# A displaced 5x5 Gaussian convolution on group-normalised data: order of GpSimd's work at the superblock border, idle products, first loads

**Profile.** How to read it: one execution, slowest core, us unless ns; L and a number is a source line. 1 busy time by engine, 2 the same in 40 slices (tenths; PEclk the granted TensorE clock), 3 DMA queues, 4 the chain that set the end, 5 groups by cost and what they waited for, 6 DMA issues and landing times.

```text
span 1166.0 us, 114171 instructions
## 1 busy us (share of the span) xinstructions
PE 1151.8 (99%) x50576; PEld 1125.5 (97%) x50576; DVE 953.2 (82%) x1373; ACT 785.5 (67%) x873; POOL 970.4 (83%) x1743
## 2 busy tenths in 40 slices
PE   9999999999999999999999999999999999999997
PEld 9899999999999999999999999999999999999997
DVE  8788888888888888888888888888888888888863
ACT  4676766667666676676767666676676766667664
POOL 7788888888888888888888888888888888888884
PEclk9999999999999999999999999999999999999999
DMA  8699999999999999999999999999999999999966
GB/s 273 237 383 382 364 355 369 359 358 358 349 360 356 355 361 352 359 355 357 355 354 358 353 357 358 352 359 356 353 356 353 358 350 363 359 347 362 353 212 211
DMA packets 409760, 402.93 MB, mean 346 GB/s; under 512 B 16528, under 2 KB 409744, under 8 KB 409744
## 3 DMA queue, kind: packets, MB, share of 16 engines
q1 hardware_dynamic: 204944, 201.41, 52.1%
q10 hardware_dynamic: 204800, 201.36, 50.0%
HBM read 201.38 MB, written 201.33 MB: 345 GB/s over the span
## 4 chain that ended last, share of the span: by engine, by line
PE 98%; issue 1%; POOL 0%; DVE 0%; DVEq 0%; POOLq 0%
PE ps L700 62%; PE ps L711 33%; PE ps L692 2%; PE ps L761 1%; DVE xin L513 0%; POOL var L308 0%; POOL rstd L310 0%; POOL ay L264 0%; POOL norm L326 0%; POOL ax L273 0%; DVE both L495 0%; POOL summands L286 0%; POOL spread L306 0%; POOL bias L312 0%; POOL inner L303 0%
## 5 line engine op out<-in xcount | busy, mean ns | idle before, releaser
L700 PE MATMUL ps<-ay,norm 32*128 32x128 f32 x24608 | 757.4, 275 | 1.0 <-DVEq L573 1.0
L700 PEld LDWEIGHTS ps<-ay,norm 32*128 32x128 f32 x24608 | 719.0, 187 | 9.7 <-ACTq L679 1.1
L485 DVE BATCH_NORM_STATS2 stats<-xin 128x6 f32<-128x512 f32 x768 | 488.7, 693 | 1.5 <-DMA xin<-in_x_dram 1.3
L624 ACT ACTIVATE y<-ps 128x1536 f32<-128x1536 f32 (+1 forms) x256 | 329.2, 1286 | 149.9 <-PE ps L700 149.7
L711 PE MATMUL ps<-ax,y 64*64 64x64 f32 x24576 | 392.1, 219 | 5.5 <-issue 5.4
L711 PEld LDWEIGHTS ps<-ax,y 64*64 64x64 f32 x24576 | 373.0, 135 | 22.6 <-issue 7.3
L326 POOL TENSOR_SCALAR norm<-xin,rstd,bias 128x768 f32<-128x768 f32 x256 | 296.5, 1159 | 104.3 <-PE ps L700 85.8
L513 DVE TENSOR_TENSOR xin<-ps,xin 128x1024 f32<-128x1024 f32 x256 | 313.2, 1224 | 82.9 <-PE ps L711 82.0
L613 ACT ACTIVATE norm<-xin,bias,rstd 128x768 f32<-128x768 f32 x256 | 263.0, 1027 | 168.6 <-DVE xin L513 82.5
L317 POOL TENSOR_TENSOR xin<-x,xin 128x512 f32<-128x512 f32 x256 | 321.0, 1276 | 7.6 <-ACT x L641 7.5
L641 ACT ACTIVATE x<-ps 128x512 f32<-128x512 f32 x256 | 150.5, 588 | 45.1 <-PE ps L711 45.0
(11 more groups left out here) (62 smaller groups left out, 273.4 us busy)
## 6 DMA issues: line engine op xcount, KB each, us to landing
xin<-in_x_dram SPq DMA_DIRECT2D x512, 384.0 KB, 6.9
out_dram<-xin ACTq DMA_DIRECT2D x512, 384.0 KB, 6.7
off<-in_L_conv_offset_dram SPq DMA_DIRECT2D x1, 48.0 KB, 3.2
```

Of the source, the lines that this page charges most:

```text
L485: nc.vector.bn_stats(stats[:, s // PAIR % RING, s % PAIR, n, :], xin[:, s].rearrange("p (g q) f -> p q f g", g=GROUPS)[:, n]).then_inc(bn_ ...
L624: nc.scalar.activation(y[:, v].rearrange("p k r a m -> p a (k r) m")[:, 0:lanes], ps[:, v, 0:lanes, 0:POS * P].rearrange("p a (n m) -> p a ...
L700: last = nc.tensor.matmul(ps[:, v, a, P * k:P * (k + 1)], norm[rows, v, r, P * k:P * (k + 1)], ay[rows, k, r, :], start=(r == 0), stop=(r ...
```

**Old kernel.**

| what | value |
| --- | --- |
| median of three executions | 1166.61 us (1166.39 to 1168.48) |
| the profiled execution: time, span | 1167.79 us, 1166.0 us |
| PE busy, mean granted clock | 1151.8 us (99%), 0.999 |
| DVE, ACT, POOL busy | 953.2, 785.5, 970.4 us |
| read and written | 201.38 MB and 201.33 MB, 345 GB/s over the span |

**Computes.**

```python
v = x.reshape(B, 32, 12, H, W)                    # group norm over 12 channels
g = ((v - mean(v)) / sqrt(var(v) + 1e-5)).reshape(x.shape)
off_round = round(offset); sub = offset - off_round
disp = shift(g, off_round)                        # whole pixels, zero outside
d = grid5x5 + sub
kernel = exp(-sum(d * d) / (2 * 0.5 ** 2)); kernel /= sum(kernel)
out = x + depthwise_conv_5x5(disp, kernel)        # padding 2
```

**Modification.** On GpSimd, before the loop, `make_summands(1, 1)` goes ahead of `column_matrices(0)`. At the border `add_third` of the even step goes ahead of `coefficients`, and `column_matrices` goes between `coefficients` and `add_third` of the odd step, where it had been last. `idle` is written by ScalarE as squares of `0.7317 * grid_i` once GpSimd's iotas are done, where VectorE had set it to 0.7; the first run of idle products has 4 passes, not 7, and the one ahead of the loop is gone. SyncE loads 12 steps ahead of its wait, not 10.

```diff
-FIRST = 10
+FIRST = 12
...
+            make_summands(1, 1, early=True)
             column_matrices(0)
-            make_summands(1, 1, early=True)
 
             make_summands(2, 2)
             coefficients(1, 1, early=True, used=False)
...
-                if s == STEPS - 1 and not tail:
+                border = s == STEPS - 1 and not tail
+                if border:
                     fill_rows(c + 1)
+                    add_third(t - 1, s - 1)
                 if s % PAIR == 1:
                     if not (tail and s // PAIR + LEAD >= STEPS // PAIR):
                         coefficients(p + LEAD, (s // PAIR + LEAD) % 2)
-                    add_third(t - 1, s - 1)
+                    if border:
+                        column_matrices(c + 1)
+                    if not border:
+                        add_third(t - 1, s - 1)
                     add_third(t, s)
-                if s == STEPS - 1 and not tail:
-                    column_matrices(c + 1)
...
-                dve.memset(idle[:], 0.7).then_inc(idle_made, 1)
...
+            act.wait_ge(consts, 2 * LANES)
+            nc.scalar.activation(idle[:], grid_i[:, 0:2, :].rearrange("p k w -> p (k w)"), ACT.Square,
+                                 scale=0.7317).then_inc(idle_made, 1)
             act.wait_ge(taps_sq, 1)
...
             pe.wait_ge(idle_made, 1)
-            idle_products(7, 1)
+            idle_products(4, 1)
             pe.wait_ge(filled, FILLS)
             pe.wait_ge(first_summands, 1)
             sum_stats(0)
...
             sum_stats(1)
-            idle_products(1, 0)
             with pe.Fori(1, TOTAL + 1, PAIR) as one:
```

**Estimate beforehand.** TensorE, busy for 99% of the span, was taken as the bound, so only its gaps could be gained. Terms of 6.7 + 1.0 + 0.9 = 8.6 us, less 0.6 us, gave 1158.6 us, range 1156.6 to 1163.0 us.

**Effect.** About level: a run takes 0.2% less time than it did.

| | before | changed |
| --- | --- | --- |
| median, 13 executions each | 1167.90 us (1166.14 to 1168.88) | 1165.25 us (1164.29 to 1166.67) |
| ratio, 95% interval | | 0.998 (0.9972 to 0.9989) |
| span of the profiled execution | 1166.0 us | 1163.4 us |
| PE busy | 1151.8 us | 1146.3 us |
| mean granted clock | 0.999 | 0.994 |

The kernel is 2.65 us faster, 0.2%, where 8 us had been forecast from 1166.61 us. The busy time of PE fell by 5.5 us, but 128 records of idle products are gone as well, so this number tells little; the stages have to be read one by one. The profiled execution of the changed kernel took 1165.29 us, close to the median.

The account below looks back on a forecast made before the run.

Parts of the forecast that it names:

- the start: Before and early in TensorE's loop: gains of 1.0 us and 0.9 us, with 0.6 us taken off.
- The border: At fifteen superblock borders: ScalarE no longer waits for GpSimd's third of the even step; 0.45 us each, 6.7 us.
- The idle pass: Ahead of TensorE's loop: without this pass the third pair's summands, ready at 24.73 us, are taken 1.0 us earlier.
- the sentence on a slower kernel: Start and borders: early loads, a falling clock or the later odd third could give 1172 us; slower by over 0.2%: 0.04.
- Twelve loads: At the start: loading two steps earlier removes VectorE's 1.35 us wait for step 11, which holds TensorE for 0.9 us.
- The gap of 1.56 us at 32.45 us: TensorE's unexplained gap, which may swallow part of the gain at the start; 0.6 us taken off for it.
- The first run of idle products: At the start: begins some 4 us later and should still end before the first summands at 12.8 us; no gain.

**Why the prediction was wrong.**

The forecast was 1158.6 us (1156.6 to 1163.0), measured were 1165.25 us. The direction was right; the gain was 2.65 us, with 8 us forecast. The main cause is the start: TensorE reaches the first border (the end of the first of 16 superblocks) 3.24 us later than before (100.41 against 97.17 us), because the change makes it stand there and its clock falls behind the stands, and this takes back over half of the 5.8 us that the borders give. The stands come from the idle products taken out ahead of the loop and from the two early loads. The prediction had a gain of 1.3 us at the start, 1.0 and 0.9 us less 0.6 us.

**The border: mechanism right, term mis-sized.** The prediction gave 0.45 us to each of 15 borders, 6.7 us, as ScalarE would no longer wait for GpSimd's third of the even step. The wait is gone. With the new order at the border and nothing else the kernel took 1162.80 us against 1167.73 us, 4.9 us less; the trace of the whole change has 5.8 us from the first border on, 0.39 us a border, and those of the other kernels with the new order have 5.2 to 6.0 us. The pair of steps at the border still takes 8.89 us and not the 8.77 us of an ordinary pair: ScalarE's `norm` starts 0.40 us after the copy ahead of it, behind the issue of two stores (103.98 us, 1.44 us). The prediction took the whole excess that it had read at a later border, 0.45 us, as gained; the pair at 592 us went from 9.21 to 8.84 us.

**The idle pass: the step that failed.** TensorE's last pass of idle products before its loop, which the change takes out, was read as 1.0 us of work in the way, since the summands of the third pair were ready at 24.73 us and taken at 25.75 us. They are indeed taken earlier, at 24.43 us. But TensorE had nothing to do for 2.00 us ahead of that, the granted clock fell to 0.50, and the next 128 records took 6.54 us, against 3.93 us before. A second fall, behind a stand of 1.56 us at 35 us, made the next pair 1.6 us longer. With that pass put back the kernel took 1163.55 us, 1.7 us less; with only that pass taken from the kernel before, 1168.66 us, 0.9 us more. So the removal costs 0.9 to 1.7 us where the sum had 1.0 us of gain. Either median alone is hardly clear of chance; the traces have the same sign. In the sum of the prediction the clock stood at one value; the fall was named only in the sentence on a slower kernel, and there without a size from rows. How much it costs varies between executions: six of the 13 of the changed kernel have a mean granted clock of 0.994 and take 1165.02 to 1166.67 us, the other seven 0.996 to 0.999 and 1164.29 to 1165.29 us. By the medians of the two groups that is 1.1 us. Even the fastest of the seven is 5.7 us above the forecast, so the clock's fall is not the whole miss. Of 15 executions of kernels with the pass put back and all else of the change, or all but the first run of idle products, none is below 0.997.

**Twelve loads: the step that failed with it.** The change loads 12 steps ahead of SyncE's wait and not 10, and the sum had 0.9 us of gain for it. VectorE's wait of 1.35 us for step 11 and TensorE's gap of 0.9 us behind it do go, as forecast. The prediction's sentence on a slower kernel had the other half: the loads run while TensorE passes its loop for the first time. With 12 loads on top of the border alone the kernel took 1164.27 us against 1162.80 us, 1.5 us more; the changed kernel with 10 loads took 1163.73 us against 1165.25 us, 1.5 us less. With the border alone a packet of instructions comes at 27.0 us, and TensorE passes that place of its code without a stop; with 12 loads it comes at 30.8 us, TensorE stands 2.36 us there, at the 30th record of its columns products, and the clock falls behind that. The gap of 1.56 us at 32.45 us that the prediction called unexplained is of this kind: it ends 2.7 us behind a packet of instructions that starts at 31.3 us. That the stands are waits for TensorE's code is shown by their places: in all eight traces they lie at the same records of the program, moved by 33 or 34 when 32 records of idle products are taken out, and TensorE goes on 2.3 to 2.7 us after such a packet starts. That the packets come late because they queue behind the data is argued from their times and from the length of the stands (1.0 to 1.6 us in all with 10 loads, 1.9 to 2.7 us with 12), not tried by itself. The term of the loads was thus 2.4 us off, 0.9 us of gain against 1.5 us of loss, and the 0.6 us taken off for the gap covered a quarter of it. The prediction took them off as gain that the gap might swallow; that the change would lengthen the gap was not in the sum.

**The first run of idle products: no part of it.** The change makes it four passes on squares of numbers and not seven on a constant. It ended before the first summands, as forecast, and these were taken at 12.73 us instead of 13.15 us. With seven passes on a constant the kernel took 1163.67 us, with four on squares 1163.55 us, both with the last pass in place.

**The sum as measured.** Border -4.9 us, loads +1.5 us, last pass +0.9 to +1.7 us; GpSimd's summands of the second pair ahead of the matrices, by the medians, some -0.6 us (border, 12 loads and all idle products took 1164.27 us without that swap, 1163.67 us with it; in the traces the first border came 0.7 us earlier). That makes -2.3 to -3.1 us; measured -2.65 us. Each ratio is known to about 0.1%, 1.2 us, so that the sum comes out this well is in part luck, and single terms of 1 us rest on the traces and on their agreement in two pairs of kernels, not on the medians alone.

**What to carry to other kernels.**

Before filler work on TensorE is counted as time to gain, work out from the rows how long the engine will stand without it, and price the products behind the gap at the lower clock: here 2.0 us of idle time made 128 records cost 6.5 us instead of 3.9 us. Loads issued early are not free while an engine runs through its code for the first time: look at the instruction packets among the transfers, and at "issue" gaps inside a row of products where the program has no wait. A gap that stays at the same record when its time moves belongs to a place in the code. When a change has parts at the border and at the start, measure the part that repeats 15 times alone; here it was better than the whole.

**What the hardware showed that I had not expected.**

- From 1.13 to 18.8 us the kernel before gave TensorE idle products almost without a pause, and the idle records stayed at 416 ns; the first at 270 ns came with the rows products behind 26 us. These idle products kept the engine busy in the profile, and its clock did not rise during them.
- The granted clock reads 1.00 for the time ahead of the first rise, where records have 416 ns. Durations of like records, not the clock's column, show the level there.
- The clock fell behind stands of 1.54, 1.56, 2.00 and 2.36 us, but not behind stands of 1.56 us in the kernel before and of 1.84 us in the one with the idle pass put back. So whether it falls varies with the execution at these lengths; behind 1.20 us it did not fall in these traces. In the changed kernel the windows read 0.50 from 24 to 30 us and again from 38 to 40 us, in the one with the border and 12 loads from 34 to 36 us, with TensorE busy nearly all the time.
- TensorE went on 2.3 to 2.7 us after a packet of queue q8 started, in every stand inside the first columns products of the eight traces. The queue brought four packets of 0.02 MB in an execution of about 1160 us, all in the first 60 us.
- The kernel with a full-clock rows product ahead of the summands had the longer gap (2.00 us against 0.98 us): finishing early and then waiting gave the time away again through the clock.
